# Weight spreads three tiles behind the products, the last tile's weights from VectorE in three pieces, and two set-up and copy jobs moved to ScalarE

### What does this kernel compute?

```python
scores = jnp.einsum('bld,d->bl', padded_embeddings, w_att) + b_att[0]
mask = jnp.arange(L)[None, :] < lengths[:, None]
scores = jnp.where(mask, scores, -jnp.inf)
attn = jax.nn.softmax(scores, axis=-1)
pooled = jnp.einsum('bld,bl->bd', padded_embeddings, attn)
mu = jnp.mean(pooled, axis=-1, keepdims=True)
var = jnp.var(pooled, axis=-1, keepdims=True)
normed = (pooled - mu) * jax.lax.rsqrt(var + LN_EPS)
return normed * ln_gamma + ln_beta
```

### Which lines change?

- GpSimd's order becomes multiply(i), spread(i-3); for the last two tiles it catches up with spread(i-2). The last tile is spread by VectorE alone, in pieces of 5, 9 and 11 rows, and TensorE waits for each piece (before: GpSimd 9 rows, VectorE 16).
- The last tile's GpSimd part is rows 3 to 8 in one multiply; VectorE takes 19 of its rows. The last but one tile is loaded in two pieces, and the last one's first piece has 9 rows instead of 8.
- VectorE's chain starts after 6 rows of an even tile instead of 5; the mean and variance of a finished round move one row earlier.
- ScalarE computes the penalties after the first tile and copies the raw sums of a finished round, both VectorE's before. It copies a pair's sums in the middle of an odd tile, not at the end of an even one. VectorE finds the padding after the first tile instead of the second.

```diff
-    LAST_LOADS = ((0, 8), (8, 17), (17, 22), (22, ROWS))
+    LATE_LOADS = ((0, 12), (12, ROWS))
+    LAST_LOADS = ((0, 9), (9, 17), (17, 22), (22, ROWS))
     POOL_PARTS = ((3, 8), (8, 12))
+    LAST_POOL_PARTS = ((3, 9),)
     POOL_FIRST, POOL_ROWS = 3, 9
-    DVE_SPREAD = 9
+    END_SPREADS = ((0, 5), (5, 14), (14, ROWS))
...
+    def dve_rows_of(g, i):
+        parts = pool_parts_of(g, i)
+        return [j for j in range(ROWS) if not parts[0][0] <= j < parts[-1][1]]
...
             def step(g, i):
                 multiply(g, i)
-                if since(g, i, 2):
+                if since(g, i, 3) and not is_last(g, i):
+                    spread(g, i - 3)
+                if is_late(g, i) or is_last(g, i):
                     spread(g, i - 2)
 
             each_tile(pool, step)
             spread(LAST_ROUND, SLOTS - 2)
-            spread(LAST_ROUND, SLOTS - 1, lo=0, hi=DVE_SPREAD)
...
-            act.wait_ge(rest_ps_ready, 1)
-            act.copy(rest_rep[:, :], z_ps[:, D:3 * D + 1]).then_inc(rest_rep_ready, 1)
...
+            def add_penalty():
+                act.wait_ge(rest_rep_ready, 1)
+                act.wait_ge(is_pad_ready, 1)
+                act.activation(penalty, is_pad[:, :, :], ACT.Identity, bias=b_rep, scale=MASKED).then_inc(penalty_ready, 1)
+
+            def copy_raw(g):
+                act.wait_ge(stats_ready, g + 1)
+                act.copy(of_round(raw, g), raw_ps[:, 0:D]).then_inc(raw_copied, 1)
...
+                    if n == 0 and is_first(g, i):
+                        act.wait_ge(rest_ps_ready, 1)
+                        act.copy(rest_rep[:, :], z_ps[:, D:3 * D + 1]).then_inc(rest_rep_ready, 1)
                     if n == 0 and is_last(g, i):
                         exponentials(g, i - 1, LAST_PAIR)
                     elif n == 0 and since(g, i, 2) and i % 2 == 0:
                         exponentials(g, i - 2, pair_of(g, i) - 1)
                         exponentials(g, i - 1, pair_of(g, i) - 1)
-                if since(g, i, 4) and i % 2 == 0:
-                    copy_partial(g, i - 4)
+                    elif n == 0 and since(g, i, 5) and i % 2 == 1:
+                        copy_partial(g, i - 5)
+                if is_first(g, i):
+                    add_penalty()
                 if since(g, i, SLOTS) and i % SLOTS == 3:
                     square_z(g + i // SLOTS - 1)
+                if since(g, i, SLOTS) and i % SLOTS == 4:
+                    copy_raw(g + i // SLOTS - 1)
 
             each_tile(act, step)
+            copy_partial(LAST_ROUND, SLOTS - 6)
             copy_partial(LAST_ROUND, SLOTS - 4)
             exponentials(LAST_ROUND, SLOTS - 1, LAST_PAIR + 1)
...
-                pe.wait_ge(weights_ready, tile(g, i) + 1)
+                if not is_last(g, i):
+                    pe.wait_ge(weights_ready, tile(g, i) + 1)
                 for j in range(ROWS):
-                    if is_last(g, i) and j == DVE_SPREAD:
-                        pe.wait_ge(end_weights_ready, 1)
+                    if is_last(g, i):
+                        for n, (lo, hi) in enumerate(END_SPREADS):
+                            if j == lo:
+                                pe.wait_ge(end_weights_ready, n + 1)
...
-            CHAIN_AT = 5
+            CHAIN_AT = 6
...
-                    dve.tensor_copy(of_round(raw, done), raw_ps[:, 0:D]).then_inc(raw_copied, 1)
...
-            dve.tensor_tensor(
-                weights[:, b, DVE_SPREAD:ROWS, half * TB:(half + 1) * TB],
-                probs[:, b, DVE_SPREAD:ROWS].unsqueeze(2).to_broadcast([P, ROWS - DVE_SPREAD, TB]),
-                sel[:, TB:2 * TB].unsqueeze(1).to_broadcast([P, ROWS - DVE_SPREAD, TB]),
-                ALU.mult).then_inc(end_weights_ready, 1)
+            for lo, hi in END_SPREADS:
+                dve.tensor_tensor(
+                    weights[:, b, lo:hi, half * TB:(half + 1) * TB],
+                    probs[:, b, lo:hi].unsqueeze(2).to_broadcast([P, hi - lo, TB]),
+                    sel[:, TB:2 * TB].unsqueeze(1).to_broadcast([P, hi - lo, TB]),
+                    ALU.mult).then_inc(end_weights_ready, 1)
```

More of the change, by code:

```diff
@@ L57, in is_last, with is_late, pool_parts_of @@
         return isinstance(g, int) and tile(g, i) == LAST
+    def is_late(g, i):
+        return isinstance(g, int) and tile(g, i) == LAST - 1
     def loads_of(g, i):
-        return FIRST_LOADS if is_first(g, i) else LAST_LOADS if is_last(g, i) else LOADS
+        return (FIRST_LOADS if is_first(g, i) else LAST_LOADS if is_last(g, i) else
+                LATE_LOADS if is_late(g, i) else LOADS)
+    def pool_parts_of(g, i):
+        return LAST_POOL_PARTS if is_last(g, i) else POOL_PARTS
+    def dve_rows_of(g, i):
+        parts = pool_parts_of(g, i)
+        return [j for j in range(ROWS) if not parts[0][0] <= j < parts[-1][1]]
     def load_with(g, i, j):
         return [k for k, (lo, hi) in enumerate(loads_of(g, i)) if lo <= j < hi][0]
-    DVE_ROWS = [j for j in range(ROWS) if not POOL_PARTS[0][0] <= j < POOL_PARTS[-1][1]]
     def each_tile(eng, step):
@@ L107, in attention_pool_layernorm @@
         is_pad = sb("is_pad", [P, TILES, ROWS])
-        dve_prods = sb("dve_prods", [P, 2, ROWS - POOL_ROWS, D])
+        dve_prods = sb("dve_prods", [P, 2, len(dve_rows_of(LAST_ROUND, SLOTS - 1)), D])
         pool_prods = sb("pool_prods", [P, 2, POOL_ROWS, D])
@@ L157, in attention_pool_layernorm @@
         x_first_landed = [sem(f"x_first_landed{k}") for k in range(1, len(FIRST_LOADS))]
+        x_late_landed = [sem(f"x_late_landed{k}") for k in range(1, len(LATE_LOADS))]
         x_end_landed = [sem(f"x_end_landed{k}") for k in range(1, len(LAST_LOADS))]
+        is_pad_ready = sem("is_pad_ready")
+        penalty_ready = sem("penalty_ready")
+        gamma_ps_ready = sem("gamma_ps_ready")
         dve_scores = sem("dve_scores")
@@ L188, in row_vector, with landed_of @@
             return v.rearrange("(o d) -> o d", o=1)
+        def landed_of(g, i, k):
+            if k == 0:
+                return x_landed[i % SLOTS]
+            return (x_first_landed if is_first(g, i) else x_late_landed if is_late(g, i) else x_end_landed)[k - 1]
         def wait_landed(eng, g, i, k):
[L192 to L195, removed]
+            eng.wait_ge(landed_of(g, i, k), 16 * (g + i // SLOTS + 1) if k == 0 else 16)
         def of_round(buf, g):
@@ L206, in load @@
                 for k, (lo, hi) in enumerate(loads_of(g, i)):
-                    landed = x_landed[s] if k == 0 else (x_first_landed if is_first(g, i) else x_end_landed)[k - 1]
                     sp.dma_start(xs[s][:, lo:hi, :].rearrange("p j d -> p (j d)"),
-                                 x_tiles[tile(g, i), :, lo * D:hi * D]).then_inc(landed, 16)
+                                 x_tiles[tile(g, i), :, lo * D:hi * D]).then_inc(landed_of(g, i, k), 16)
             for i in range(SLOTS):
@@ L258, in multiply @@
                 waited = -1
-                for lo, hi in POOL_PARTS:
+                for lo, hi in pool_parts_of(g, i):
                     k = load_with(g, i, hi - 1)
@@ L267, in multiply, with spread @@
                                        ALU.mult).then_inc(prods_ready, 1)
-            def spread(g, i, lo=0, hi=ROWS):
+            def spread(g, i):
                 b, half = i % BUFS, i % 2
@@ L274, in spread @@
                 pool.tensor_tensor(
-                    weights[:, b, lo:hi, half * TB:(half + 1) * TB],
-                    probs[:, b, lo:hi].unsqueeze(2).to_broadcast([P, hi - lo, TB]),
-                    sel[:, TB:2 * TB].unsqueeze(1).to_broadcast([P, hi - lo, TB]),
+                    weights[:, b, :, half * TB:(half + 1) * TB],
+                    probs[:, b, :].unsqueeze(2).to_broadcast([P, ROWS, TB]),
+                    sel[:, TB:2 * TB].unsqueeze(1).to_broadcast([P, ROWS, TB]),
                     ALU.mult).then_inc(weights_ready, 1)
@@ L303, in sum_row @@
                 done = act.activation(prods, prods, ACT.Copy, accum_out=scores[:, i % BUFS, j:j + 1])
-                if j == POOL_PARTS[-1][1] - 1:
+                if j == pool_parts_of(g, i)[-1][1] - 1:
                     done.then_inc(act_scores, 1)
@@ L327, in step @@
                     act.wait_ge(masked_ready, pair_of(g, i) - 1)
-                for n, (lo, hi) in enumerate(POOL_PARTS):
+                for n, (lo, hi) in enumerate(pool_parts_of(g, i)):
                     act.wait_ge(prods_ready, 2 * tile(g, i) + n + 1)
@@ L435, in expand_lengths, with find_padding @@
                                 len_end[:, :].unsqueeze(2).to_broadcast([TILES, TB, SEGS])).then_inc(len_exp_ready, 1)
-            def make_penalty():
+            def find_padding():
                 dve.wait_ge(len_p_ready, 1)
@@ L440, in make_penalty @@
                                   len_ps.unsqueeze(2).to_broadcast([P, TILES, ROWS]),
-                                  ALU.is_ge).then_inc(setup_step, 1)
-                dve.wait_ge(setup_step, 4)
```

(37 more changed lines are left out.)

### Where does the old version spend its time?

One profiled execution on the slowest core, in us unless ns is written; L12 is line 12 of the kernel. 1 busy time (PEld: TensorE's weight loads), 2 busy tenths in 40 slices (PEclk: granted clock), 3 DMA queues, 4 the chain that ended last, 5 costly groups with the idle time before them and its releaser, 6 DMA issues.

```text
span 147.3 us, 5798 instructions
## 1 busy us (share of the span) xinstructions
PE 74.1 (50%) x1704; PEld 62.7 (43%) x1704; DVE 126.7 (86%) x1142; ACT 104.4 (71%) x668; POOL 117.9 (80%) x112
## 2 busy tenths in 40 slices
PE   3040038252688544466824378544437352547890
PEld 2020037242566434455724357443436242446880
DVE  1559999989989898989999898989997989999343
ACT  2148657978777777779787777777787978777470
POOL 7607769797979889797979798997979797979310
PEclk9999999999655999955799965999986999996599
DMA  4999999999999999999999999999999999300002
GB/s 119 431 435 435 423 423 428 422 423 424 424 420 425 415 421 424 428 417 431 428 415 431 424 424 431 424 421 435 424 424 431 428 417 407 153 3 2 0 4 71
DMA packets 5944, 52.89 MB, mean 359 GB/s; under 512 B 677, under 2 KB 1320, under 8 KB 2088
## 3 DMA queue, kind: packets, MB, share of 16 engines
q1 hardware_dynamic: 5872, 52.69, 85.6%
q10 hardware_dynamic: 56, 0.00, 0.0%
HBM read 52.43 MB, written 0.26 MB: 358 GB/s over the span
## 4 chain that ended last, share of the span: by engine, by line
POOL 44%; DMA 19%; issue 16%; PE 9%; ACT 7%; SPq 1%; DVE 1%; POOLq 1%; ACTq 0%; DVEq 0%
POOL pool_prods L264 36%; DMA x_slot<-r_padded_embeddings_dram 19%; POOL weights L274 9%; PE partial_ps L390 8%; ACT pool_prods L303 5%; ACT probs L312 1%; SPq L208 1%; PE raw_ps L410 0%; POOLq L257 0%; POOLq L273 0%; DVE result L515 0%; DVE scaled L505 0%; DVE stats L498 0%; ACT partial L318 0%; POOLq L70 0%
## 5 line engine op out<-in xcount | busy, mean ns | idle before, releaser
L456 DVE CUSTOM_DVE_ANT_0 dve_prods<-x_slot,vec_ps 128x128 f32<-128x128 f32 x512 | 112.3, 279 | 7.1 <-DMA x_slot<-r_padded_embeddings_dram 6.2
L303 ACT ACTIVATE pool_prods<-pool_prods 128x128 f32<-128x128 f32 x288 | 84.7, 295 | 27.5 <-POOL pool_prods L264 26.7
L390 PE MATMUL partial_ps<-x_slot,weights 128*32 128x128 f32 x1600 | 68.9, 319 | 62.0 <-POOL weights L274 62.0
L264 POOL TENSOR_TENSOR pool_prods<-x_slot,w_rep 128x640 f32<-128x640 f32 x64 | 89.2, 1414 | 6.2 <-DMA x_slot<-r_padded_embeddings_dram 6.1
L390 PEld LDWEIGHTS partial_ps<-x_slot,weights 128*32 128x32 f32 x1600 | 57.1, 128 | 71.7 <-POOL weights L274 67.3
L303 ACT ACTIVATION_READ_ACCUMULATOR pool_prods<-pool_prods 128x1 f32 x288 | 53.8, 187 | 0.0
L456 DVE DVE_READ_ACCUMULATOR2_ANT scores<- 128x1 f32 x512 | 41.8, 82 | 0.0
L274 POOL TENSOR_TENSOR weights<-probs,sel 128x400 f32<-128x400 f32 (+1 forms) x32 | 27.5, 859 | 16.3 <-ACT probs L312 16.3
L312 ACT ACTIVATE probs<-masked,neg_max 128x25 f32<-128x25 f32 x32 | 9.6, 302 | 1.1 <-DVE neg_max L490 1.1
L410 PE MATMUL raw_ps<-partial,fold 128*32 128x128 f32 x32 | 7.8, 337 | 0.4 <-ACT partial L318 0.4
L467 DVE TENSOR_TENSOR masked<-scores,penalty 128x50 f32<-128x50 f32 (+1 forms) x17 | 3.4, 202 | 5.2 <-ACT pool_prods L303 5.2
(11 more groups left out here) (45 smaller groups left out, 27.5 us busy)
## 6 DMA issues: line engine op xcount, KB each, us to landing
x_slot<-r_padded_embeddings_dram SPq DMA_DIRECT2D x30, 1600.0 KB, 16.4
x_slot<-r_padded_embeddings_dram SPq DMA_DIRECT2D x3, 512.0 KB, 5.6
x_slot<-r_padded_embeddings_dram SPq DMA_DIRECT2D x2, 576.0 KB, 9.2
x_slot<-r_padded_embeddings_dram SPq DMA_DIRECT2D x1, 320.0 KB, 13.9
x_slot<-r_padded_embeddings_dram SPq DMA_DIRECT2D x1, 192.0 KB, 13.9
out_dram<-result SPq DMA_DIRECT2D x1, 192.0 KB, 2.1
out_dram<-result SPq DMA_DIRECT2D x1, 64.0 KB, 1.6
rows_in<-in_L_rec_w_att_dram ACTq DMA_DIRECT2D x1, 0.5 KB
```

Of the source, the lines that this page charges most:

```text
L264: pool.tensor_tensor(pool_prods[:, i % 2, lo - POOL_FIRST:hi - POOL_FIRST, :], xs[i % SLOTS][:, lo:hi, :], w_rep[:, :].unsqueeze(1).to_bro ...
L303: done = act.activation(prods, prods, ACT.Copy, accum_out=scores[:, i % BUFS, j:j + 1])
L390: done = pe.matmul(into[PB * q:PB * (q + 1), 0:D], weights[:, b, j, :], xs[i % SLOTS][:, j, :], start=(m < GROUPS), stop=(m >= 2 * ROWS - ...
L456: done = dve.tensor_tensor_reduce(dve_prods[:, i % 2, n, :], xs[i % SLOTS][:, j, :], w_ps, 1.0, 0.0, ALU.mult, ALU.add, scores[:, i % BUFS ...
```

### How long did it take before?

| | before |
|---|---|
| time, median of three | 148.1 us |
| the profiled execution's own time | 149.02 us |
| its span in the trace | 147.3 us |
| busy: VectorE, GpSimd, ScalarE, TensorE | 126.7, 117.9, 104.4, 74.1 us |
| GpSimd multiplies (L264), 64 | 89.2 us busy, 1414 ns mean |
| GpSimd spreads (L274) | 27.5 us busy; 16.3 us idle before them, released by ScalarE's exponentials |
| HBM read | 52.43 MB |
| share of the last chain | GpSimd 44%, DMA 19%, issue 16%, TensorE 9%, ScalarE 7% |

### What was predicted before the run?

A GpSimd, ScalarE and VectorE loop slightly slower than the loads was taken as the bound; afterwards loads pace it. Last mask 129.5 us plus 8.9 us gives span 138.4 us, plus 0.8 us gives 139.2 us; range 137.4 to 142.5 us.

### Faster or slower?

Change in run time: -1.7%.

The changed kernel takes 145.61 us (median of 10 runs, 145.33 to 145.86) against 148.06 us before: 2.45 us less, ratio 0.983, 95% interval 0.981 to 0.985. It is faster, by about a quarter of what was forecast (139.2 us).

The account below looks back on a forecast made before the run.

Parts of the forecast that it names:

- The cause of the gain: GpSimd's 0.75 us idle per late pair goes with spreads three tiles behind; its pair falls from 7.94 to 7.2 us.
- how far the kernel was behind its loads: End of run: loads stop near 126.5 us and the kernel runs 20.8 us more, having fallen behind the data.
- last landing: End of the loads, taken from the row of GB/s moved: near 126.5 us.
- from it to the last mask: VectorE finishes tile 30, then 19 rows and a chain of the last tile; last mask at about 129.5 us, 3.0 us.
- from the mask to the end of the span: Stretch after VectorE's last mask: 8.9 us instead of 9.5 us, span ending near 138.4 us.
- time over span: Kernel time beyond the profiled span: 0.8 us, as before.
- the last exponential: After the last mask: held 1.2 us by a copy that waited for TensorE, it may come sooner.
- The pair's wait: Late pairs: GpSimd idles 0.75 us before one spread of each pair, until ScalarE's exponentials; a pair takes 7.94 us.
- the split spread: Last tile: spreading in pieces saves about 0.4 us of TensorE's wait; TensorE's backlog takes some back.
- The strongest way to the other side: VectorE and ScalarE wait for each other about 0.8 us a pair; pair stays 7.9 us, time 148 us; no separate chance.

### Why was the prediction wrong?

**The cause of the gain was named rightly.** The prediction said that GpSimd stood 0.75 us in each pair until the exponentials were there, that spreading three tiles behind removes this wait, and that the loads then set the pace. All three hold. GpSimd's idle time before the spreads fell from 16.3 to 1.5 us, and with the spreads put back to two tiles behind, and nothing else, the kernel took 148.1 us again instead of 145.6 us. The main cause of the measured gain is this order: VectorE starts the last tile 0.2 us behind its landing (130.1 against 129.9 us), where it was 2.8 us behind (132.7 against 129.9 us). The landing meant here is that of the tile's last piece. The execution of 132.7 us was 1.0 us longer than its median; in the kernel with the old order put back, in an execution 0.1 us over its median, the tile began at 132.5 us, 2.3 us behind. The gain needs the new handling of the last tiles too: with the old handling put back the kernel took 146.8 us, so without that handling the order gives 1.3 us of the 2.45 us. The jobs moved to ScalarE and the later start of VectorE's chain are in that 1.3 us; they were not taken back by themselves.

**The step that failed is how far the kernel was behind its loads.** The prediction took the end of the loads from the profile's row of GB/s moved, 126.5 us, found the end of the kernel 20.8 us later, and took that as work that could be drawn close to the data. The miss was 145.6 - 139.2 = 6.4 us, in four terms (the last 0.1 us is between the changed kernel's median and its profiled execution):

| term | forecast | measured | late by |
|---|---|---|---|
| last landing | 126.5 us | 129.9 us | 3.4 us |
| from it to the last mask | 3.0 us | 4.7 us | 1.7 us |
| from the mask to the end of the span | 8.9 us | 9.1 us | 0.2 us |
| time over span | 0.8 us | 1.8 us | 1.0 us |

*The landing, 3.4 us.* The row of moved bytes is a sum over 16 DMA engines, and it falls off when most are done. A tile is ready when the slowest is. In both kernels the first engine finished the last load at 126.1 us and the last one at 129.9 us. The change of the engines' order won nothing of these 3.4 us: with the old order put back the last landing was at 130.2 us. With the loads alone and nothing computed, the last landing was at 126.8 us and the slowest engine 0.85 us behind the first. With the loads and 1200 tiny VectorE instructions it was at 134.8 us, one engine alone being late, by 0.9 us for each of nine instruction fetches. The kernels before and after fetch 16 and 15 times by their pages, between 15 and 80 us but for the last one or two. The slowest engine's lag behind the first is 0.5 us (before) and 0.8 us (after) at tile 2 and 4.0 us at tile 13, which lands at 60.7 us; from there to the end it is 3.8 to 4.0 us. Before, it grew in four steps, of 0.5 us at tile 3 and of 1.0 us at tiles 6, 10 and 13, each with a fetch in the 4 us before that landing; the three fetches after that (66 to 77 us) added nothing to it. That fetches delay a DMA engine is shown, in one execution; that they make up the kernel's lag is inferred from these times, since no kernel was run that computes without them, and why some fetches cost the slowest engine nothing stays open.

*VectorE's work after a landing, 1.7 us.* The prediction let the last tile be worked on in pieces as it came in. VectorE was not free for that. Tile 29 landed at 122.1 us, and from there VectorE worked without idling through tile 29 with the norm's small jobs, tile 30 and the last tile with its 19 rows, until the last mask at 134.6 us. That is 12.5 us of work behind that landing. The last tile's first piece had landed at 127.4 us, but VectorE was with tile 30 until 130.1 us. VectorE's load before that does not matter: with 63 row operations fewer in the tiles before the last three the kernel took 145.7 us, and VectorE waited 21.9 us for loads instead of 9.5 us.

*From the last mask to the end, 0.2 us.* The prediction hoped that the last exponential, held 1.2 us by a copy that waited for TensorE, would come sooner. It was still held, by 1.0 us (the maximum was ready at 135.8 us, the exponential began at 136.8 us).

*Time over span, 1.0 us.* The prediction set the median, 148.1 us, against the span, 147.3 us, of an execution that had itself taken 149.0 us. The offset of one and the same execution is 1.7 us before and 1.8 us after.

**The pair's wait was real, but it cost little in the first half of the run.** The kernel before needed 7.94 us for two tiles where a steady stream of loads needs 7.7 us, and the prediction took the loop of the three engines for what bounds the whole kernel. Up to tile 13 it did not: the slowest DMA engine was itself losing time, tiles 6, 10 and 13 landed 4.8 to 4.9 us after the tile before them and not 3.84 us, and each time VectorE began them within 0.1 us of their landing. GpSimd began tile 14 within 0.1 us of its landing (64.58 against 64.52 us). From there on the landings came every 3.84 us, 7.7 us for two tiles, and GpSimd took 8.0 us, so it was 2.6 us behind at tile 30 (128.55 against 125.98 us):

```profile
64.58 2.78 POOL L264 TENSOR_TENSOR pool_prods<-x_slot,w_rep 128x640 f32<-128x640 f32 x2 [0.17 <-DMA x_slot<-r_padded_embeddings_dram]
...
128.55 2.79 POOL L264 TENSOR_TENSOR pool_prods<-x_slot,w_rep 128x640 f32<-128x640 f32 x2
```

That, and not the 6 us that the row of moved bytes seemed to show for the last tile, was there to win.

**The last tiles.** The prediction gave the split spread 0.4 us. With the old handling of the last tiles put back, the kernel took 146.8 us, so this part is worth 1.15 us. The stretch behind the last mask was 0.4 us longer, as was forecast for the split; what the prediction had at nothing lies ahead of the mask. There VectorE stood 1.25 us for ScalarE's sums of 9 rows, and the new division (6 rows there, 19 on VectorE) trades this wait for three more rows, so that the mask comes 0.7 us sooner. It pays only with the new order: with the old order, the new tail and the moved jobs gave nothing (148.1 us). Why they give nothing there was not isolated.

**The strongest way to the other side did not come.** The fear was that VectorE and ScalarE would now hold each other up. VectorE has no wait left for ScalarE's sums before its masks (5.2 us before).

### What carries over to other kernels?

Take the end of a load from its landing, or from the consumer that it releases, and never from the row of moved bytes: the difference here was 3.4 us, more than the whole gain. When removing a wait, ask what the work would be bound by in each stretch without it; here the kernel before was within 0.1 us of that bound at tile 14 of 32. A span goes with its own execution's time, not with the median.

### What did the runs show of the hardware?

Instruction fetches share the DMA engines with the data. In a kernel of loads and 1200 tiny VectorE instructions, run once, nine fetches of 8 KB cost one of the 16 engines 0.9 us each although each packet took 0.31 to 0.33 us, and the loss stayed to the end of the stream; the other engines did not take over any of its work, as far as their unchanged ends show. The last load landed 8.1 us later than in the kernel of loads alone, also run once (134.84 against 126.77 us). The Trainium skill, "Runtime: NRT & Kernel Launch", section "Instruction fetch mechanics", says that a sequencer fetches its code over a DMA queue of its own and that the cost of crossing a block is mostly hidden. Here it was hidden neither from the loads (one engine paid 8.3 us for the nine) nor from VectorE, which ran instructions of 62 ns and paused eight times for 1.4 to 1.7 us.
